# Tile 1's chunk 7 gathered by indirect DMA instead of looked up by one-hot products

### What does this kernel compute?

```python
e = jnp.stack([tbl_0[ids[:, 0]], ..., tbl_38[ids[:, 38]]], axis=1)   # 2048 x 39 x 32
p = e[:, ROW, :]
q = e[:, COL, :]
z = jnp.einsum('bpc,apc,bpa->bp', p, L0_rec_w, q)                    # 2048 x 741
h = jnp.concatenate([z, dense_ctx], axis=1)
h = jnp.maximum(h @ W_top1 + b_top1, 0.0)                            # 512
h = jnp.maximum(h @ W_top2 + b_top2, 0.0)                            # 256
y = h @ W_top3
```

### What was edited?

The pair (tile 1, chunk 7) is no longer looked up. Its 16 gathers are added to the 108 of the tile, and the 124 are paced over the same 100 products, from the 97th gather on. Its entry leaves the last third of tile 0's list and becomes a turn in batch 4 of tile 1, which gets a list of its own, `SECOND_TILE`. The MLP pieces are spread for each tile by its own list.

```diff
@@ -31,7 +31,7 @@
 
 def hot(c):
 
-    return c[1] in HOT_TABLES and (c[1] != 2 or c[0] == 0)
+    return c[1] in HOT_TABLES and (c[1] != 2 or c[0] == 0) and c != (1, 7)
 
 
 def gathered(c):
@@ -120,7 +120,7 @@
 ES = 4
 
 PACED_FROM, PACED_FIRST, STEPS_FIRST = 36, 60, 36
-GATHERS_PER_TILE = 108
+GATHERS_PER_TILE, MORE_GATHERS = 108, 16
 
 
 def gather_step(n):
@@ -128,7 +128,9 @@
     n -= PACED_FROM
     if n < PACED_FIRST:
         return 1 + n * STEPS_FIRST // PACED_FIRST
-    return 1 + STEPS_FIRST + (n - PACED_FIRST) * NS // GATHERS_PER_TILE
+    n -= PACED_FIRST
+    second = GATHERS_PER_TILE + MORE_GATHERS
+    return 1 + STEPS_FIRST + (n * NS // second if n < second else NS + (n - second) * NS // GATHERS_PER_TILE)
 
 
 
@@ -152,7 +154,11 @@
 FIRST_TILE = ((2, 0, 0, (0, 0, 0, 1, 1, 1, 1, 1)), (7, 0, None, (1, 1, 1, 2, 2, 2, 2, 2, 2, 2)), (3, 0, 3, ()), (4, 0, 7, ()),
               (8, 0, None, (8, 9, 9, 10, 10, 11, 11, 12, 12, 13)), (5, 0, 19, ()),
               (1, 1, None, (20, 21, 22, 22, 23, 24, 25, 25, 26, 27)), (6, 0, 28, ()), (9, 0, 31, ()),
-              (7, 1, None, (32, 32, 33, 33, 34, 35, 35, 36, 37, 38)), (2, 1, 40, ()), (0, 1, 43, ()), (3, 1, 48, ()))
+              (2, 1, 39, ()), (0, 1, 43, ()), (3, 1, 48, ()))
+SECOND_TILE = ((7, 0, 4, ()), (4, 0, 8, ()), (8, 0, None, (9, 9, 10, 10, 11, 11, 12, 12, 13, 13)), (5, 0, 17, ()),
+               (1, 1, None, (18, 19, 20, 20, 21, 22, 23, 24, 24, 25)), (6, 0, 26, ()),
+               (7, 1, None, (27, 28, 29, 30, 31, 32, 33, 33, 34, 35)), (9, 0, 36, ()),
+               (2, 1, 39, ()), (0, 1, 43, ()), (3, 1, 49, ()))
 OTHER_TILES = ((8, 0, None, (0, 1, 1, 2, 3, 4, 4, 5, 6, 6)), (4, 0, 7, ()),
                (1, 1, None, (8, 9, 10, 11, 12, 13, 14, 15, 16, 17)), (5, 0, 19, ()),
                (7, 1, None, (20, 21, 22, 23, 24, 24, 25, 26, 27, 27)), (6, 0, 28, ()), (9, 0, 36, ()),
@@ -172,7 +178,7 @@
 
 
 def chunks_of_tile(t):
-    return [x for x in (OTHER_TILES if t else FIRST_TILE) if t + x[1] < NT]
+    return [x for x in (FIRST_TILE, SECOND_TILE, OTHER_TILES, OTHER_TILES)[t] if t + x[1] < NT]
 
 
 ORDER = [(0, g) for g in BEGIN] + [(t + nxt, g) for t in range(NT) for g, nxt, turn, slices in chunks_of_tile(t)]
@@ -275,12 +281,12 @@
 NI = len(ITEM)
 
 
-def spread_mlp(last):
+def spread_mlp(t):
 
     work = {}
-    for b in range(3, 39 if last else 48):
-        slices = sum(list(x[3]).count(b) for x in OTHER_TILES if not (last and x[1]))
-        work[b] = 3 * slices + (3 if any(x[2] == b for x in OTHER_TILES) else 0)
+    for b in range(3, 39 if t == NT - 1 else 48):
+        slices = sum(list(x[3]).count(b) for x in chunks_of_tile(t))
+        work[b] = 3 * slices + (3 if any(x[2] == b for x in chunks_of_tile(t)) else 0)
     taken = []
     for n in range(len(MLP)):
         b = min(work, key=lambda b: (work[b], b))
...
@@ -289,11 +295,11 @@
     return sorted(taken)
 
 
-MLP_AT = {last: spread_mlp(last) for last in (False, True)}
-
-
-def mlp_pieces(batch, last):
-    return [piece for piece, b in zip(MLP, MLP_AT[last]) if b == batch]
+MLP_AT = {t: spread_mlp(t) for t in range(1, NT)}
+
+
+def mlp_pieces(batch, t):
+    return [piece for piece, b in zip(MLP, MLP_AT[t]) if b == batch]
 
 
 def ends_tile(tile):
```

More of the change, by code:

```diff
@@ L729, in _ @@
                     if t:
-                        for piece in mlp_pieces(b, t == NT - 1):
+                        for piece in mlp_pieces(b, t):
                             mlp_piece(t - 1, *piece)
@@ L880, in _ @@
                     if t:
-                        for layer, m, k in mlp_pieces(b, t == NT - 1):
+                        for layer, m, k in mlp_pieces(b, t):
                             if k == LAYER_INPUTS[layer] - 1:
```

### What does the profiler show before the change?

The page is one execution under the profiler, slowest core; times in us unless marked ns, Lnnn a source line. Parts: engine busy times, 40 slices in busy tenths (PEclk is TensorE's granted clock), DMA queues, the critical chain, the costliest instruction groups (busy, mean ns, idle before and its releaser), DMA issues.

```text
span 841.6 us, 11032 instructions
## 1 busy us (share of the span) xinstructions
PE 717.8 (85%) x4240; PEld 286.3 (34%) x4240; DVE 611.6 (73%) x773; ACT 115.2 (14%) x205; POOL 409.6 (49%) x424
## 2 busy tenths in 40 slices
PE   1327868769898799998988999999988999999998
PEld 0013323223343244343333434433333433444343
DVE  4227657659897799878876888887767986887860
ACT  3112321111221101010110100011011010111002
POOL 6733465654656556555665555555655555100000
PEclk9758879989999999999999999999999999999999
DMA  7223484445656665453756547263665645334400
GB/s 219 88 61 99 148 304 126 148 124 183 222 170 197 207 203 191 149 180 102 225 179 210 174 145 249 85 210 110 220 200 167 210 121 200 126 115 163 132 1 0
DMA packets 68304, 133.94 MB, mean 159 GB/s; under 512 B 13509, under 2 KB 23384, under 8 KB 68124
## 3 DMA queue, kind: packets, MB, share of 16 engines
q1 hardware_dynamic: 44828, 109.39, 38.6%
q10 hardware_dynamic: 9984, 16.94, 5.7%
q0 software_dynamic: 13440, 6.91, 5.4%
HBM read 104.68 MB, written 28.51 MB: 158 GB/s over the span
## 4 chain that ended last, share of the span: by engine, by line
PE 62%; DVE 18%; issue 9%; another core or an unknown queue 8%; ACT 1%; DMA 1%; SPq 1%; ACTq 0%; DVEq 0%
PE u_ps L633 21%; PE z_ps L657 19%; DVE prod L967 12%; PE m_ps L670 7%; PE t_ps L584 5%; DVE one_hot L955 5%; PE m_ps L672 2%; PE t_ps L565 1%; PE u_ps L692 1%; PE u_ps L701 1%; PE m_ps L674 1%; PE t_ps L684 1%; PE m_ps L684 1%; DMA hot_idx<-hot 1%
## 5 line engine op out<-in xcount | busy, mean ns | idle before, releaser
L967 DVE TENSOR_TENSOR prod<-u_ps,eT 128x1024 f32<-128x1024 f32 x400 | 470.2, 1217 | 143.8 <-PE u_ps L633 71.9
L450 POOL DMA_INDIRECT e_rows<-in_tbl_dram,idx x420 | 409.4, 975 | 311.0 <-DVE prod L967 193.1
L633 PE MATMUL u_ps<-e,w 128*128 128x512 f32 x800 | 268.1, 445 | 62.9 <-DVE prod L967 53.1
L657 PE MATMUL z_ps<-prod,sel 128*32 128x512 f32 x1600 | 232.9, 633 | 0.4 <-issue 0.4
L633 PEld LDWEIGHTS u_ps<-e,w 128*128 128x128 f32 x800 | 133.9, 194 | 221.4 <-DVE prod L967 112.5
L584 PE MATMUL t_ps<-one_hot,tb 125*32 125x512 bf16 x1344 | 110.7, 400 | 39.1 <-DVE one_hot L955 25.4
L955 DVE TENSOR_SCALAR one_hot<-hot_idx,row 125x512 bf16<-125x512 f16 (+2 forms) x296 | 109.2, 425 | 39.1 <-remote 28.3
L584 PEld LDWEIGHTS t_ps<-one_hot,tb 125*32 125x32 bf16 x1344 | 46.4, 101 | 121.9 <-issue 80.2
L657 PEld LDWEIGHTS z_ps<-prod,sel 128*32 128x32 f32 x1600 | 34.7, 109 | 117.0 <-issue 102.1
L670 PE MATMUL m_ps<-zT,w1s 128*128 128x512 f32 x144 | 74.4, 598 | 0.0
L763 ACT CAST parts<-t_ps 128x512 fp32r<-128x512 f32 (+1 forms) x40 | 23.4, 586 | 306.2 <-PE t_ps L584 109.8
(11 more groups left out here) (55 smaller groups left out, 145.8 us busy)
## 6 DMA issues: line engine op xcount, KB each, us to landing
w<-w_rows SPq DMA_DIRECT2D x100, 512.0 KB
e<-scratch SPq DMA_DIRECT2D x54, 512.0 KB
scratch<-parts SPq DMA_DIRECT2D x54, 256.0 KB
w_rows<-h ACTq DMA_DIRECT2D x48, 256.0 KB
e_rows<-in_tbl_dram,idx POOLq DMA_INDIRECT x420
hot_idx<-hot SPq DMA_DIRECT2D x12, 512.0 KB
h<-in_w_dram ACTq DMA_DIRECT2D x12, 256.0 KB
e<-scratch SPq DMA_DIRECT2D x6, 384.0 KB
```

Of the source, the lines that this page charges most:

```text
L450: pool.indirect_dma_start(e_rows[:, r, n, D * q:D * q + D], None, tables[f], bass.IndirectOffsetOnAxis(ap=idx[:, t, f * TPG + n:f * TPG + ...
L633: last = nc.tensor.matmul(u_ps[:, s % 2, place, :], w4[:, p % WR, (u % PW) * P:(u % PW + 1) * P], e4[:, E4_SLOT[g], j - C * g, :], start=T ...
L657: last = nc.tensor.matmul(z_ps[D * quad:D * quad + D, z % 2, :], sel[:, D - 1 - row:2 * D - 1 - row], prod[:, (NS * t + n) % PR, place, :] ...
L967: nc.vector.tensor_tensor(prod[:, s % PR, :, :], u_ps[:, s % 2, :, :], e, ALU.mult).then_inc(s_mul, 1)
```

### What were the times without the change?

| what | value |
|---|---|
| time, median of 3 (lowest to highest) | 848.93 us (845.5 to 849.65) |
| profiled execution: its time, its span | 843.44 us, 841.6 us |
| mean granted TensorE clock | 0.941 |
| PE busy | 717.8 us (85%) |
| DVE busy | 611.6 us (73%) |
| POOL busy | 409.6 us (49%), 420 gathers |
| ACT busy | 115.2 us (14%) |
| chain that ended last | PE 62%, DVE 18%, issue 9%, unknown queue 8% |

### What was expected?

With PE and DVE both full in batches 32 to 38, at most 5.2 us return, somewhat more if the wait shrinks; less 1 us for store and loads, about 5.5 us net was expected: 843.5 us, between 837 and 850.

### What happened to the run time?

The edit cost 1.8% of the run time.

The changed kernel takes 859.26 us (median of 10 runs, 851.51 to 867.69) against 844.24 us for the kernel before in the same comparison (836.41 to 849.65). The ratio is 1.0181, with a 95% interval of 1.0133 to 1.0229: about 15 us slower, where some 5.5 us faster had been forecast. The ratios of this document are worked out from fast runs alone, so they can differ from the quotient of the two medians beside them, by up to some 0.4%. The profiled execution took 860.51 us, its span is 858.7 us, and its mean granted clock is 0.922 instead of 0.941.

What follows compares the result with a forecast made beforehand.

Steps and rivals of the forecast that it cites:

- The look-up's matmuls and one-hot slices: Tile 0, batches 32 to 38: removing 8.0 us of PE and 8.4 us of DVE work should come off the end.
- the seven batches of the look-up themselves: Batches 32 to 38 of tile 0, 3.57 us each against 2.83 plain: at most 5.2 us come back.
- The gathers cost no end time: Tile 1's 124 gathers: GpSimd has 79.0 us idle, and their 157 us fit in roughly 185 us, so no cost.
- The store and loads of the chunk: Tile 1, chunk 7: turned in batch 4, stored in 5, needed in 9; some 11 us for store and loads, costing 1 us.
- at worst the kernel ends at 852 us: Strongest opposing case: chunk 7's loads queue behind its store, delay weight pieces and eat the gain; about 852 us, slower 0.13.
- The wait behind the look-ups, 4.50 us: Behind batches 32 to 38: a transfer's wait that may shrink as a 512 KB index load goes, returning somewhat more than 5.2 us.

### Why was the prediction wrong?

The main cause of the slowdown is the 16 gathers themselves. Added alone to the kernel before, to a place nobody reads, 16 gathers took the time from 855.99 to 873.41 us (ratio 1.0207, 1.0166 to 1.0248), about as much as the whole change cost (1.0181, 1.0133 to 1.0229). By which way a gather does it stays open.

- **The look-up's matmuls and one-hot slices are on the path that sets the end, worth some 5 to 6 us.** Right in size, in part by luck. With nine of the look-up's ten slices left out, and nothing in their place, the kernel took 838.93 us against 844.16, a ratio of 0.9926. But 5.2 us had been worked out for the seven batches of the look-up themselves, from 25 us for them; the trace before has 26.5 us, and they took 23.9 without the look-up, 2.6 us less. The rest of the gain came elsewhere.
- **The gathers cost no end time, since GpSimd has 79.0 us idle beside 112.2 us busy and 157 us of gathers fit into 185.** This is the step that failed. The sum on GpSimd's time was right: 64 memsets with about the busy time of the 16 gathers (15.9 and 15.5 us), at the same places, changed nothing that the runs can tell (ratio 1.0012, 0.9967 to 1.0056). The price of a gather to the end was put at nothing, and that was wrong: it holds up the other engines in a way that GpSimd's row does not show. It came to 17.4 us for 16 added (1.1 us each), 11.0 us gained by leaving 16 out (0.7 us each), and, as the difference between the change and the kernel with the look-up left out, (1.0181 - 0.9926) x 844 = 21.5 us or 1.3 us each, in which the turn of the chunk (0.65 us of PE) is held too; its store and loads are the same with a look-up.
- **The store and loads of the chunk in tile 1's batches 4 to 9 are tight and cost 1 us; at worst the kernel ends at 852 us.** The side was named, the mechanism was not the one. With the chunk turned in batch 0 and the old order the ratio was 1.0192, no better, and the gathers added without store or load cost the same. The new order of tile 1's work alone gave 0.9974.
- **The wait behind the look-ups, 4.50 us, might shrink.** The wait at that place did go, but others came, one of 6.12 us and one of 4.42 us among them: the waits released by what the profile does not show grew from 15.8 to 35.6 us between products 36 and 137. That the 4.50 us were a transfer's, as the prediction read them, is not shown.

The clock may have a share in the loss, and nothing here shows it to be the root. In the changed kernel it was granted 0.88 between products 36 and 137 instead of 0.95, and four matmuls behind a long stop took 2.35 us instead of 1.21. Yet with 16 gathers added to the kernel before, a loss of the same size came at 0.93; and with the look-up's matmuls put back on PE, where the clock of those seven batches rose from 0.81 to 0.94, the kernel took 863.48 us against 844.16 (1.0251, 1.0190 to 1.0313), no better than the change.

What stays open is by which way a gather holds up the others. It isn't GpSimd's busy time, nor the bytes (16 added gathers of 16 rows instead of 128 cost no less, 878.84 us against 855.99), nor the density of the pacing (spread evenly, the changed kernel took 871.83 us against 855.99, a ratio of 1.0220). Left are its 32 packets on the DMA queues, and the way in which it is issued. No run puts the same packets on a queue by plain transfers, which would tell the two apart.

The traces give a hint, and no proof. Every stop of 2 us or more before a product, the first product left out, has packets of gathers in it, 22 such stops in the kernel before and 30 in the changed one; after the last gather no product waits for a release that the profile does not show, though loads go on. But a gather is itself held back until a product is done, so this alone does not tell which holds up which. Other traffic is not needed: a stop of 4.52 us in the kernel before, up to 153.77 us, has 128 packets of gathers and none of another queue. Around 250 us in the changed kernel there was other traffic: gathers' packets came late there, then together, and the stopped engines went on within a microsecond or two. VectorE waited there for nothing but TensorE's work, whose last matmuls before the stop end at 248.6 us in the trace, and went on at 251.75. The Trainium skill says in "DMA: Bandwidth & Descriptors", section "Issuing engines are not separate DMA queues", that transfers from any issuing engine run on the same 16 DMA engines and interleave. The changed kernel's trace agrees, with packets of three queues between 250 and 251 us (86, 59 and 54); that this sharing makes the stops is not shown.

### What carries over to other kernels?

An engine's idle time says what its own instructions cost, not what they trigger: price a gather, like any transfer, by adding or leaving out a few that nobody uses, and measure the end. Where the chain of waits has stops without a named releaser, their sum is the first thing to compare between two traces. Replacing 8 us of work on each of two busy engines, worth 6.2 us of end time, by 16 gathers is a loss here once a gather is dearer than 0.4 us (6.2 us / 16).

### What did the runs show of the hardware?

- An indirect gather of 128 rows of 128 bytes costs the end 0.7 us (16 left out) to 1.1 us (16 added), though GpSimd was busy for only 106.0 of 185.2 us in the stretch concerned; with 16 rows it has the same 32 packets and costs no less, 1.4 us.
- GpSimd's memsets of 128 x 156 numbers, 15.9 us in all, cost nothing that shows (ratio 1.0012, 0.9967 to 1.0056), although DVE and PE were busy beside them.
- The mean granted clock of a whole execution does not order these times. With 16 gathers fewer, the profiled execution had 0.969 and took 833.58 us; the other three had 0.938 to 0.942 and took 832.18 to 832.63. The kernel before had 0.923 to 0.941 in the same comparison, so that a clock of 0.969 comes with fewer gathers is not shown.
